# DLRM tower with a two-layer interaction network: chunk 0 gets a program of its own

### What does this kernel compute?

```python
e = jnp.stack([tbl_0[ids[:, 0]], ..., tbl_31[ids[:, 31]]], axis=1)      # (1024, 32, 64)

def _cin_forward(inputs, Ws, bs):          # W0 (128, 32*32), W1 (128, 64*32)
    x0 = h = inputs
    finals = []
    for i in range(2):
        z = jnp.einsum('bhd,bmd->bhmd', h, x0).reshape(batch, H * M, dim)
        out = jax.nn.relu(jnp.einsum('bcd,oc->bod', z, Ws[i]) + bs[i][None, :, None])
        if i == 0:
            h = out[:, :64, :]
            finals.append(out[:, 64:, :])
        else:
            finals.append(out)
    return jnp.sum(jnp.concatenate(finals, axis=1), axis=-1)

z = _cin_forward(e, (W0, W1), (b0, b1))
h = jnp.concatenate([z, dense_ctx], axis=1)
h = jnp.maximum(h @ W_top1 + b_top1, 0.0)
h = jnp.maximum(h @ W_top2 + b_top2, 0.0)
y = h @ W_top3                              # (1024, 1)
```

### Which lines change?

Chunk 0 leaves the common program. It is worked in two halves of 512 columns, 20 units of half width through six half slots of the whole ring, all in fp32: no high and low parts, and the weights are read as they lie in the staging buffer and in w1_sb. Its store is counted by halves; x4, front and back are loaded by halves, the second part of front by ScalarE's queue. The order becomes: 16 of the 20 half units, layer 0 of chunk 1, the last four half units, layer 0 of chunk 2; then the loop's step from chunk 1 on. The load of `table_base` moves to ScalarE's queue, that of `dense` to the end of SyncE's program. Semaphore counts shift by one chunk; those lines are left out.

```diff
+HALVES0 = 2
+HALF = COLS // HALVES0
+FIRST = [(h, ("l0", j)) for h in range(HALVES0) for j in range(2)]
+FIRST += [(h, u) for us in (L1[:4], L1[4:]) for h in range(HALVES0) for u in us]
+FIRST_SLOTS = 6
...
-        order = [(0, u) for u in L0]
-        for k in range(CHUNKS):
-            order += [(k, u) for u in L1[:EARLY]]
-            order += [(1, u) for u in L0] if k == 0 else []
-            order += [(k, u) for u in L1[EARLY:]]
+        order = [(1, u) for u in L0] + [(2, u) for u in L0]
+        for k in range(1, CHUNKS):
+            order += [(k, u) for u in L1]
             order += [(k + 2, u) for u in L0] if k + 2 < CHUNKS else []
         pairs = [x for x in order if x[1] != "squares"]
         whole_units = [x for x in pairs if SPLIT.get(x[1]) != PAIR]
...
+        def first_slot(h, unit):
+            n = (first(h, unit) - 1) % FIRST_SLOTS
+            return whole[n // HALVES0][:, :, half(n % HALVES0)]
+
+        def first_weights(unit, e):
+            if unit[0] == "l0":
+                return w0_stage[:, unit[1] * PAIR + e, :]
+            if (unit, e) in WHOLE:
+                return w1_sb[:, WHOLE.index((unit, e)), :]
+            return w1_stage[:, CUT.index((unit, e)), :]
...
+        def first_shifts(g, lo, hi, h):
+            src = twice((0, 0))[GROUPS * lo + g + 1:GROUPS * lo + g + 1 + FIELDS, half(h)]
+            return bass.AP(src.tensor, src.offset, [[COLS, FIELDS], [GROUPS * COLS, hi - lo], [1, HALF]])
...
+            rows((1, 1))
+            low_part((0, 1), ("l0", 1))
+            gather((1, 1))
+            pool.wait_ge(dve_low_made, count(dve_lows, (1, 0), ("l0", 0)))
+            low_part((1, 0), ("l0", 1))
...
             store((0, 0))
-            wait_stored((0, 0))
-            load_x4((0, 0))
-            load_front((0, 0), 0)
-            load_front((0, 0), 1)
+            for h in range(HALVES0):
+                sp.wait_ge(first_stored[h], 16 * GROUPS // HALVES0)
+                for g in range(GROUPS):
+                    rows = slice(g * FIELDS, (g + 1) * FIELDS)
+                    sp.dma_start(x4[rows, half(h)], twice((0, 0))[0:FIELDS, half(h)]).then_inc(first_x4_in[h], 16)
+                for g in range(GROUPS):
+                    rows = slice(g * FIELDS, (g + 1) * FIELDS)
+                    sp.dma_start(front[0][rows, 0:PAIR, half(h)], first_shifts(g, 0, PAIR, h))\
+                        .then_inc(first_front0_in[h], 16)
             store((0, 1))
-            load_back((0, 0))
+            for h in range(HALVES0):
+                for g in range(GROUPS):
+                    rows = slice(g * FIELDS, (g + 1) * FIELDS)
+                    sp.dma_start(back[rows, :, half(h)], first_shifts(g, FRONT, SHIFTS, h))\
+                        .then_inc(first_back_in[h], 16)
             wait_stored((0, 1))
-            sp.wait_ge(unit_made, count(pairs, (0, 0), ("l0", 1)))
-            sp.wait_ge(squares_made, 1)
+            sp.wait_ge(first_made, first(1, ("l0", 1)))
+            sp.wait_ge(first_squares_made, HALVES0)
             load_x4((0, 1))
             load_front((0, 1), 0)
             load_front((0, 1), 1)
             store((1, 0))
+            sp.wait_ge(first_made, first(1, ("a", 1)))
+            sp.wait_ge(unit_made, count(pairs, (0, 1), ("l0", 1)))
+            sp.wait_ge(squares_made, 1)
+            wait_stored((1, 0))
+            load_x4((1, 0))
+            load_front((1, 0), 0)
+            load_front((1, 0), 1)
+            sp.wait_ge(first_made, len(FIRST))
+            load_back((0, 1))
+            store((1, 1))
...
+            def first_product(h, unit):
+                kind, j = unit
+                n = first(h, unit)
+                if unit == ("l0", 0):
+                    dve.wait_ge(first_x4_in[h], 16 * GROUPS)
+                    dve.wait_ge(first_front0_in[h], 16 * GROUPS)
...
+                if n > FIRST_SLOTS:
+                    dve.wait_ge(first_used, n - FIRST_SLOTS)
+                x = x4 if kind == "l0" else h_a if kind == "a" else h_b
+                a = x[:, half(h)].rearrange("p (a n) -> p a n", a=1).to_broadcast([128, PAIR, HALF])
+                if j * PAIR < FRONT:
+                    b = front[0][:, j * PAIR:(j + 1) * PAIR, half(h)]
+                else:
+                    b = back[:, j * PAIR - FRONT:(j + 1) * PAIR - FRONT, half(h)]
+                dve.tensor_tensor(first_slot(h, unit), a, b, ALU.mult).then_inc(first_made, 1)
...
-            product((0, 0), ("l0", 0))
-            product((0, 0), ("l0", 1))
-            low_squares((0, 0))
-            low_part((0, 0), ("l0", 0))
+            for h, unit in FIRST[:-4]:
+                first_product(h, unit)
+            product((0, 1), ("l0", 0))
+            product((0, 1), ("l0", 1))
+            low_squares((0, 1))
+            low_part((0, 1), ("l0", 0))
+            for h, unit in FIRST[-4:]:
+                first_product(h, unit)
+            product((1, 0), ("l0", 0))
+            product((1, 0), ("l0", 1))
+            low_squares((1, 0))
+            low_part((1, 0), ("l0", 0))
...
+            def first_use(h, unit):
+                kind, j = unit
+                acc = acc0 if kind == "l0" else acc1
+                start, stop = unit in (L0[0], L1[0]), unit in (L0[-1], L1[-1])
+                x = first_slot(h, unit)
+                pe.wait_ge(first_made, first(h, unit))
+                for e in range(PAIR):
+                    last = pe.matmul(acc[:, half(h)], first_weights(unit, e), x[:, e, :],
+                                     start=start and e == 0, stop=stop and e == PAIR - 1)
+                last.then_inc(first_used, 1)
+
+            def first_squares(h):
+                pe.wait_ge(first_squares_made, h + 1)
+                pe.matmul(acc0[:, half(h)], w0_sq_sb[:, :], squares[:, half(h)], start=False, stop=False)
...
-            layer0((0, 0))
+            for h in range(HALVES0):
+                first_use(h, ("l0", 0))
+                first_squares(h)
+                first_use(h, ("l0", 1))
+            for h, unit in FIRST[2 * HALVES0:-4]:
+                first_use(h, unit)
+            pe.wait_ge(w_low_ready, 1 + len(SPLIT))
+            layer0((0, 1))
+            for h, unit in FIRST[-4:]:
+                first_use(h, unit)
+            layer0((1, 0))
...
-            square((0, 0))
-            high_part((0, 0), ("l0", 0))
-            high_part((0, 0), ("l0", 1))
-            spread_b((0, 0))
-            spread_a((0, 0))
+            for h in range(HALVES0):
+                act.wait_ge(first_stored[h], 16 * GROUPS // HALVES0)
+                for g in range(GROUPS):
+                    rows = slice(g * FIELDS, (g + 1) * FIELDS)
+                    act.dma_start(front[0][rows, PAIR:FRONT, half(h)], first_shifts(g, PAIR, FRONT, h))\
+                        .then_inc(first_front1_in[h], 16)
+            for h in range(HALVES0):
+                act.wait_ge(first_x4_in[h], 16 * GROUPS)
+                act.activation(squares[:, half(h)], x4[0:FIELDS, half(h)], ACT.Square).then_inc(first_squares_made, 1)
+            for h in range(HALVES0):
+                act.wait_ge(first_used, first(h, ("l0", 1)))
+                for g in range(GROUPS):
+                    lo = HID + (g + 1) % 2 * FIELDS
+                    last = act.activation(h_b[g * FIELDS:(g + 1) * FIELDS, half(h)], acc0[lo:lo + FIELDS, half(h)],
+                                          ACT.Relu, bias=b0_sb[lo:lo + FIELDS, 0:1])
+                last.then_inc(first_h_b_ready, 1)
+                for lo in (0, HID):
+                    last = act.activation(h_a[lo:lo + HID, half(h)], acc0[HID:OUTS, half(h)],
+                                          ACT.Relu, bias=b0_sb[HID:OUTS, 0:1])
+                last.then_inc(first_h_a_ready, 1)
             sums0((0, 0), 0, CHUNK)
+            square((0, 1))
+            high_part((0, 1), ("l0", 0))
+            high_part((0, 1), ("l0", 1))
+            square((1, 0))
+            sums0((0, 1), 0, SUMS_EARLY)
+            spread_b((0, 1))
+            high_part((1, 0), ("l0", 0))
+            spread_a((0, 1))
+            high_part((1, 0), ("l0", 1))
+            sums0((0, 1), SUMS_EARLY, CHUNK)
```

More of the change, by code:

```diff
@@ L110, in dlrm_tower @@
         TOPS = len(acc_top)
+        first_stored = [sem(f"first_stored{h}") for h in range(HALVES0)]
+        first_x4_in = [sem(f"first_x4_in{h}") for h in range(HALVES0)]
+        first_front0_in = [sem(f"first_front0_in{h}") for h in range(HALVES0)]
+        first_front1_in = [sem(f"first_front1_in{h}") for h in range(HALVES0)]
+        first_back_in = [sem(f"first_back_in{h}") for h in range(HALVES0)]
+        first_squares_made = sem("first_squares_made")
+        first_made = sem("first_made")
+        first_used = sem("first_used")
+        first_h_b_ready = sem("first_h_b_ready")
+        first_h_a_ready = sem("first_h_a_ready")
         ids_in = sem("ids_in")
@@ L159, in is_zero, with is_one @@
             return isinstance(c[0], int) and number(c) == 0
```

(122 more changed lines are left out.)

12 lines of the change are left out of this document (2 added, 10 removed).

### What did one profiled run look like?

How to read it: one execution, slowest core, us unless ns; L and a number is a source line. 1 busy time by engine, 2 the same in 40 slices (tenths; PEclk the granted TensorE clock), 3 DMA queues, 4 the chain that set the end, 5 groups by cost and what they waited for, 6 DMA issues and landing times.

```text
span 2048.7 us, 28415 instructions
## 1 busy us (share of the span) xinstructions
PE 1993.8 (97%) x6984; PEld 1313.5 (64%) x6984; DVE 1960.1 (96%) x971; ACT 1714.4 (84%) x3096; POOL 1697.5 (83%) x836
## 2 busy tenths in 40 slices
PE   2899999999999999999999999999999999999999
PEld 1566666666666666666666666666666666666664
DVE  2999999999999999999999999999999999999991
ACT  3788888888888888888888898898898888888872
POOL 3789889889889889889889889889888888888850
PEclk9899999999999999999999999999999999999999
DMA  8687787787777777777778778778778778778740
GB/s 189 139 170 160 168 173 165 165 168 167 168 165 171 167 163 173 168 161 172 167 160 178 167 156 180 167 157 178 166 159 178 162 164 176 160 168 175 162 95 0
DMA packets 120866, 330.19 MB, mean 161 GB/s; under 512 B 25617, under 2 KB 42161, under 8 KB 120850
## 3 DMA queue, kind: packets, MB, share of 16 engines
q1 hardware_dynamic: 111746, 320.01, 72.6%
q0 software_dynamic: 8192, 8.40, 2.1%
q10 hardware_dynamic: 912, 1.59, 0.3%
HBM read 313.12 MB, written 16.78 MB: 161 GB/s over the span
## 4 chain that ended last, share of the span: by engine, by line
PE 94%; DVE 2%; ACT 2%; DMA 1%; issue 1%; SPq 0%; POOL 0%; ACTq 0%; DVEq 0%; POOLq 0%
PE acc L498 92%; DVE cut L420 1%; DVE whole L420 1%; DVE low L428 1%; PE h_a L565 1%; PE acc L565 1%; PE h_b L565 1%; DMA front<-x_twice 0%; ACT acc L616 0%; ACT high L584 0%; ACT h_b L599 0%; DMA base_sb<-in_table_base 0%; ACT h_a L607 0%; POOL gath L262 0%; SPq L324 0%
## 5 line engine op out<-in xcount | busy, mean ns | idle before, releaser
L274 POOL TENSOR_TENSOR low<-cut,high 128x1024 fp32r<-128x1024 f32 x512 | 1217.9, 2410 | 229.0 <-DVE low L428 102.0
L584 ACT ACTIVATE high<-cut 128x2048 fp32r<-128x2048 f32 x384 | 736.7, 1919 | 160.6 <-DVE cut L420 148.2
L498 PE MATMUL acc<-whole,w_sb 128*128 128x512 f32 x1792 | 810.8, 592 | 0.0
L498 PE MATMUL acc<-high,w_high 128*128 128x512 f32 x1536 | 563.6, 448 | 47.9 <-ACT high L584 44.6
L498 PEld LDWEIGHTS acc<-whole,w_sb 128*128 128x128 f32 x1792 | 339.0, 189 | 327.3 <-issue 307.2
L262 POOL DMA_INDIRECT gath<-in_tables,rows_sb x256 | 472.4, 1845 | 69.9 <-issue 64.4
L498 PE MATMUL acc<-high,w_low 128*128 128x512 f32 x1536 | 477.5, 392 | 0.0
L498 PEld LDWEIGHTS acc<-high,w_high 128*128 128x128 f32 x1536 | 285.8, 189 | 209.0 <-issue 147.6
L498 PE MATMUL acc<-low,w_high 128*128 128x512 f32 x1536 | 413.1, 391 | 4.7 <-DVE low L428 2.6
L420 DVE TENSOR_TENSOR cut<-x,front 128x2048 f32<-128x2048 f32 x128 | 324.1, 2532 | 17.0 <-DMA front<-x_twice 17.0
L498 PEld LDWEIGHTS acc<-low,w_high 128*128 128x128 f32 x1536 | 289.1, 188 | 67.5 <-DVE low L428 3.3
(11 more groups left out here) (46 smaller groups left out, 1082.2 us busy)
## 6 DMA issues: line engine op xcount, KB each, us to landing
front<-x_twice SPq DMA_DIRECT2D x512, 256.0 KB, 5.9
back<-x_twice SPq DMA_DIRECT2D x256, 512.0 KB, 8.5
x<-x_twice SPq DMA_DIRECT2D x256, 128.0 KB, 2.6
x_twice<-gath SPq DMA_DIRECT2D x256, 64.0 KB, 1.6
gath<-in_tables,rows_sb POOLq DMA_INDIRECT x256, 6.9
whole<-in_w_cut ACTq DMA_DIRECT2D x1, 576.0 KB, 6.4
front<-in_wt SPq DMA_DIRECT2D x1, 512.0 KB, 11.3
w_sb<-in_w_whole ACTq DMA_DIRECT2D x1, 448.0 KB, 7.0
```

Source lines behind the costliest of these rows:

```text
L274: op = pool.tensor_tensor(l[:, e, :], made(c, unit)[:, e, :], h[:, e, :].bitcast(f32), ALU.subtract)
L498: last = pe.matmul(acc[:, cols], w, x[:, cols], start=start, stop=stop)
L584: act.activation(h[:, 0:n, :], made(c, unit)[:, 0:n, :], ACT.Copy).then_inc(high_made, 1)
```

### How fast was the old version?

| what | value |
|---|---|
| median of three runs | 2050.18 us (2049.05 to 2051.17) |
| profiled execution, its time | 2050.51 us |
| profiled execution, its span | 2048.7 us |
| granted TensorE clock, mean | 0.996 |
| PE busy | 1993.8 us (97%), 6984 instructions |
| DVE busy | 1960.1 us (96%) |
| ACT busy | 1714.4 us (84%) |
| POOL busy | 1697.5 us (83%) |
| DMA | 330.19 MB, mean 161 GB/s |

### What did the forecast say?

TensorE and VectorE were both taken as full from 100 us, so only the loop's start could move. 26 + 38 + 12 + 5.5 = 81.5 us plus 8 us of waits put the mark at 89.5, 11.4 earlier: 2038 us, range 2029 to 2047.

### What happened to the run time?

Faster: a run takes 0.65% less time than it did.

The changed kernel takes 2037.38 us (median of 4 runs, 2035.95 to 2037.63), the kernel before 2050.68 us in the same session: a ratio of 0.9935, 95% interval 0.9918 to 0.9952, 13.3 us less. The profiled execution took 2037.52 us and its span is 2035.7 us, 13.0 us under the span of before (2048.7 us).

The account below looks back on a forecast made before the run.

Parts of the forecast that it names:

- TensorE's gap between chunk 0's layers goes: Between chunk 0's layers TensorE idles 13.22 us; the change takes sums and rounding out and spreads h by halves.
- a mark on TensorE, the first matmul of layer 1 of chunk 1: At 100.91 us before, forecast to move to 89.5 us, 11.4 us earlier; everything after it should follow unchanged.
- 8 us of waits come before the loop: Chunk 1 fills the split pipeline once more: rounding 1.2 to 1.9 us, GpSimd's low part 5.67 us, about 8 us.
- half-width loads on two queues bring the first product to 24.5 us: Start of chunk 0: first product begins when half a chunk has landed, about 24.5 us instead of 27.05.
- The forecast's own objection, a way to 2054 us: Full DMA engines make half-width transfers useless; six half slots and lower clock cost 15 us more at the start; slower 0.07.
- TensorE's earlier start counts in full: With the first product at about 24.5 us TensorE would start near 26, the first term of the sum.
- unsplit fp32 costs 0.9 us a matmul: Chunk 0 on TensorE: 42 matmuls of 0.9 us make 38 us, against 30 for a split chunk.
- the lower clock costs 5.5 us: TensorE's lower clock at the start, mean 0.74 in 40 to 60 us, costs about 5.5 us.
- The sum: TensorE's way to the mark: 26 + 38 + 12 + 5.5 = 81.5 us, with about 8 us of waits 89.5 us.

### Why was the prediction right, and where its reasons were not?

The main cause: VectorE enters the loop 14.7 us earlier (first product of chunk 1 at 78.00 instead of 92.70 us), keeps 12.9 us of it at the end of chunk 1, and carries 13.0 to the end, because VectorE's side sets the pace of the loop (30.54 us a chunk, TensorE's own pace 30.30). The measured 13.3 us (2037.38 against 2050.68) are this lead to within 0.3 us.

- **That TensorE's gap between chunk 0's layers goes: right, and the largest part.** TensorE no longer waits 13.22 us there, and VectorE's first product of layer 1 comes 10.46 us earlier (38.45 instead of 48.91). With ScalarE told to wait for both halves of layer 0 before it spreads the first, the kernel took 2044.42 us: about 7 us of the 13 come from spreading the first half early (in that run's trace the wait also lowers TensorE's clock). How the rest is shared between the missing rounding and low parts of layer 0 and the earlier start was not run by itself.
- **That a mark on TensorE, the first matmul of layer 1 of chunk 1, measures the gain and everything after it follows unchanged: the step that failed.** The mark moved 10.4 us (100.91 to 90.49; 11.4 were forecast), the end 13.0. TensorE won 2.6 us after the mark by working off what it was behind. Both engines looked full (29.98 and 29.94 of 30 us), and the busy share did not tell which one sets the pace. With 16 matmuls left out just ahead of the mark TensorE was 3.2 us earlier, and by chunk 8 that was gone (2036.30 us, no clear difference). With 8.59 us more work for VectorE the kernel took 2044.57 us, and TensorE, 5.4 us late in chunk 1, slipped to 7.1 by chunk 8, as late as VectorE. There is a limit on the other side: with 4.6 us more for TensorE ahead of that mark the kernel took 2039.84 us, 2.5 us more than without, and VectorE waited 3.1 us for ScalarE, which waited for TensorE. TensorE's lag in chunk 1, from VectorE's low part of the single tile to TensorE's first matmul on its high part, was 9.6 us there and is 4.9 in the changed kernel; where the limit lies between them is not shown.
- **That 8 us of waits come before the loop: right in size, wrong in cause.** TensorE waits 8.56 us, not for rounding and GpSimd's low part but for ScalarE, which sums chunk 1's part of acc0 until 82.4 us. VectorE, which has no idle time from 74.5 us to the last chunks, does not wait for it. (The forecast put rounding at 1.2 to 1.9 us; a split unit's takes 1.91 us in the trace before, and the 1.22 us there are a pair of matmuls.)
- **That half-width loads on two queues bring the first product to 24.5 us: right time, wrong reason.** It came at 25.05 us. The store began 2.8 us earlier (11.06 instead of 13.88); with the load of table_base put back behind that of ids it began at 12.79, so that move is 1.7 of the 2.8 us, and the rest was not run by itself. Store to first product took 14.0 us, before 13.2. With chunk 0's loads back in full width on one queue the first product came at 24.84 us and the kernel took 2036.44 us. The Trainium skill ("Trainium Kernel Development and Optimization", Key Constraints) says that DMAs issued from several engines run on the same 16 DMA engines and only save issue time. The runs agree: on one queue the first product came no later. The forecast's own objection, a way to 2054 us, had two halves: that half-width loads bring nothing sooner was right, and that six half slots hold the start back by 15 us was not, since VectorE never waited for a slot in the changed kernel.
- **That TensorE's earlier start counts in full: not in every execution.** With table_base put back the kernel took 2036.25 to 2041.92 us; in the one execution with a trace (2037.94 us) the first product was 2.76 us later and the first product of layer 1 only 0.21 us, since TensorE then reached its higher clock (2.4 GHz, from 1.2) after fewer matmuls: the eight records that took 5.37 us took 3.70.
- **That unsplit fp32 costs 0.9 us a matmul: right.** Four records, two matmuls, stand 1.72 us apart, 0.86 each; 42 of them make 36 us against 38 forecast.
- **That the lower clock costs 5.5 us: nearly right.** Chunk 0's 42 matmuls took 41.1 us, 5.0 more than 42 times 0.86, and layer 0 of chunk 2, after TensorE's wait, took 8.04 us where that of chunk 1 took 6.39. With that TensorE's way to the mark came as it was added up: a start at 26.42 us, 55.5 us of matmuls and a wait of 8.56.

The sum (2050.18 - 11.4 = 2038.8, written as 2038) came out because a mark forecast to move 11.4 us, with the loop's true pacemaker left out, lies near the 13 us of VectorE's lead. That the two lie so near is luck: the time was better than the reasoning.

### What carries over to other kernels?

When two engines both look full, follow one instruction per chunk on each, in both kernels: the engine whose lead is the same from the first chunk to the last sets the pace, the other one catches up or falls back to it. What the pacemaker wins or loses at the start reaches the end nearly in full (14.7 us won gave 13.0, 8.6 us added cost 7.1); a wait of the other engine costs nothing as long as the buffers between them cover it, and how far they do has to be measured. Handing over by halves between two dependent layers can be worth more than the half's time where the wait would also drop TensorE's clock.

### What did the runs show of the hardware?

VectorE and GpSimd shut each other out. A VectorE product with both operands in SBUF (x4 and front) that meets a GpSimd low part ends about 2.15 us after it, and the trace books the wait inside the instruction. GpSimd's and VectorE's timelines of the changed kernel in mid-run:

```profile
1026.79 9.49 POOL L316 TENSOR_TENSOR low<-cut,high 128x1024 fp32r<-128x1024 f32 x4 [2.89 <-DVE low L510]
...
1036.39 9.44 POOL L316 TENSOR_TENSOR low<-cut,high 128x1024 fp32r<-128x1024 f32 x4
```

```profile
1042.97 2.28 DVE L478 TENSOR_TENSOR whole<-h_a,back 128x2048 f32<-128x2048 f32 x1
1045.17 2.81 DVE L478 TENSOR_TENSOR cut<-x,front 128x2048 f32<-128x2048 f32 x1
...
1054.81 2.28 DVE L510 TENSOR_TENSOR low<-cut,high 128x2048 fp32r<-128x2048 f32 x1
```

GpSimd ends at 1036.39 + 9.44 = 1045.83, the product at 1045.17 + 2.81 = 1047.98. Products with one operand in PSUM (h_a, h_b) take 2.28 us while GpSimd runs. So, as these rows read, the pace of 30.54 us belongs to VectorE and GpSimd together: GpSimd waits for VectorE's low part (2.89 us), and VectorE for GpSimd's last one (0.5 us, hidden in 2.81). Without that 0.5 us VectorE's own work would be about 30.0 us a chunk, an estimate from these rows and less than TensorE's 30.30; no run tested it. In chunk 1 the same meeting (GpSimd's block from 89.53 to 98.99 us, the product of 4.43 us until 101.14) is the 1.8 us that chunk 1 gave back. The Trainium skill ("GPSIMD Engine Reference", 1. Specifications) says that GpSimd's SBUF interfaces are shared with VectorE and contend with instructions that have two SBUF inputs; the trace agrees, and shows that a whole instruction waits. With ScalarE told to spread h later it went the other way too: one GpSimd low part, about 2.4 us alone, took 4.41 us beside a VectorE product.

TensorE's higher clock did not come after a fixed amount of work: it started at 26.42 us and was still at the lower pace with the weight load at 34.83 us (0.34 us, where the next took 0.19), while with table_base put back behind ids it started at 29.18 and was at the higher one by 33.98 (eight records in 3.70 us). The Trainium skill ("TensorE: Matmul & The Clock Gate", What's actually happening) calls the number of matmuls at the lower clock variable from run to run; the runs agree. The granted clock of the windows shows 1.00 in 20 to 40 us of the changed kernel although records there ran at the lower pace, so the records' own durations are the safer reading at the start.
